# Bias rows and position rows of the later stacked operands loaded ahead of the first stacking transfer

**Trace summary.** One profiled execution on the slowest core, in us unless ns is written; L12 is line 12 of the kernel. 1 busy time (PEld: TensorE's weight loads), 2 busy tenths in 40 slices (PEclk: granted clock), 3 DMA queues, 4 the chain that ended last, 5 costly groups with the idle time before them and its releaser, 6 DMA issues.

```text
span 182.4 us, 3978 instructions; the slowest of 8 cores (181.2 to 182.5 us)
## 1 busy us (share of the span) xinstructions
PE 165.5 (91%) x1365; PEld 134.4 (74%) x1365; DVE 134.2 (74%) x351; ACT 117.2 (64%) x302; POOL 99.5 (55%) x138
## 2 busy tenths in 40 slices
PE   7978989989979888889999999999895999999972
PEld 6768866758757657568769878788785788888862
DVE  0898977998799988979745577869799745557451
ACT  2756894867846645465787867585670667777680
POOL 1375764853784874004666843968240385554482
PEclk9999999999999999999999999999998799999998
DMA  4845568593049000000000000000001000000002
GB/s 123 197 131 136 141 160 226 149 221 133 22 110 266 10 7 0 5 0 0 2 5 0 0 4 2 0 0 4 0 0 57 2 0 4 0 0 2 0 4 59
DMA packets 10748, 9.95 MB, mean 55 GB/s; under 512 B 1808, under 2 KB 10320, under 8 KB 10320
## 3 DMA queue, kind: packets, MB, share of 16 engines
q1 hardware_dynamic: 10032, 9.20, 19.4%
q10 hardware_dynamic: 696, 0.49, 0.8%
HBM read 5.99 MB, written 0.52 MB: 36 GB/s over the span
## 4 chain that ended last, share of the span: by engine, by line
PE 60%; DVE 18%; issue 8%; POOL 6%; ACT 6%; DVEq 0%; ACTq 0%; POOLq 0%
PE pY L994 11%; PE pV L994 4%; PE pV L911 4%; PE pV L798 4%; DVE mx L667 3%; PE pH L981 3%; PE pS L868 3%; PE pT L897 3%; PE pX L791 3%; POOL xw L474 3%; PE pH L983 3%; PE pH L982 3%; PE pU L983 2%; PE pU L981 2%; PE pU L982 2%
## 5 line engine op out<-in xcount | busy, mean ns | idle before, releaser
L474 POOL TENSOR_TENSOR xw<-qr,xw 128x512 f32<-128x512 f32 x18 | 23.1, 1284 | 35.5 <-ACT qr L585 18.0
L994 PE MATMUL pY<-w_d,xn1T 128*128 128x128 f32 x216 | 28.9, 277 | 0.6 <-ACT kr L583 0.5
L994 PEld LDWEIGHTS pY<-w_d,xn1T 128*128 128x128 f32 x216 | 27.3, 192 | 2.8 <-issue 1.7
L771 DVE SCALAR_TENSOR_TENSOR th<-th,pH 128x512 f32<-128x512 f32 x27 | 18.5, 684 | 13.2 <-ACT th L567 12.9
L474 POOL TENSOR_TENSOR xw<-kr,xw 128x512 f32<-128x512 f32 x17 | 21.9, 1287 | 8.4 <-ACT kr L583 6.6
L667 DVE TENSOR_REDUCE mx<-pS 128x4 f32<-128x512 f32 x32 | 21.9, 684 | 4.2 <-PE pS L868 4.1
L527 ACT ACTIVATE PT<-pT 128x512 f32<-128x512 f32 x32 | 19.1, 597 | 8.6 <-PE pT L897 6.8
L583 ACT ACTIVATE qr<-pY,comb 128x128 f32<-128x128 f32 x64 | 18.3, 372 | 6.0 <-PE pY L994 5.9
L567 ACT ACTIVATE th<-pH 128x512 f32<-128x512 f32 x27 | 16.3, 604 | 8.3 <-PE pH L983 8.1
L777 DVE SCALAR_TENSOR_TENSOR xn1T<-th,pU 128x512 f32<-128x512 f32 x27 | 18.5, 686 | 1.3 <-PE pY L994 0.4
L897 PE MATMUL pT<-stacks 120*128 120x128 bf16 x128 | 15.1, 219 | 0.7 <-ACT PT L527 0.6
(11 more groups left out here) (183 smaller groups left out, 417.3 us busy)
## 6 DMA issues: line engine op xcount, KB each, us to landing
stacks<-split SPq DMA_DIRECT2D x24, 128.0 KB
gate_raw<-gate_dram SPq DMA_DIRECT2D x1, 1152.0 KB, 8.1
up_raw<-up_dram SPq DMA_DIRECT2D x1, 1152.0 KB, 9.1
w_d<-down_dram SPq DMA_DIRECT2D x1, 1152.0 KB, 7.6
xl<-x_dram SPq DMA_DIRECT2D x4, 128.0 KB, 5.0
ctxs<-ctxT_dram SPq DMA_DIRECT2D x1, 480.0 KB, 7.4
stacks<-bias_rows_dram SPq DMA_DIRECT2D x3, 128.0 KB
out_dram<-xw SPq DMA_DIRECT2D x1, 256.0 KB, 2.7
```

Of the source, the lines that this page charges most:

```text
L474: pool.tensor_tensor(so_far, yw[i % 2], so_far, ALU.add).then_inc(s.acc_ok, 1)
L771: dve.scalar_tensor_tensor(act_a[:, i % 2, :], th[:, i % 2, :], 1.0, H_BANK[SECOND[i]][:, :], ALU.add, ALU.mult).then_inc(s.a_ok, 1)
L994: last = pe.matmul(Y_BANK[SECOND[i]][:, q * SEQ:(q + 1) * SEQ], gb[:, i % 2, q * SEQ:(q + 1) * SEQ], w_d[:, e, :], start=True, stop=True)
```

**Old kernel.**

| | before |
|---|---|
| time, median of 3 runs | 184.8 us (184.57 to 185.0) |
| span of the profiled execution | 182.4 us, slowest of 8 cores (181.2 to 182.5) |
| TensorE matmul busy | 165.5 us (91%) |
| VectorE busy | 134.2 us (74%) |
| ScalarE busy | 117.2 us (64%) |
| GpSimd busy | 99.5 us (55%) |
| chain that ended last | PE 60%, DVE 18%, issue 8%, POOL 6%, ACT 6% |
| DMA queue with all loads | 9.20 MB, 19.4% of 16 engines |

**Computes.**

```python
x = x + _L0_attn_ref(_layernorm(x), wq, wk, wv, out_w, out_b)
#   scores = q @ k.T / sqrt(8) + slopes[h] * (k_pos - q_pos); causal mask; softmax; @ v; @ out_w.T + out_b
x = x + _L0_xattn_ref(_layernorm(x), ctx_1024, ctx_1024, _lenS2, _lenS2, W, b)
#   scores = Q @ K.T / sqrt(128); where(qpos >= len & kpos >= len, -1e13); softmax; @ V; @ W.T + b
x = x + _L0_ffn_ref(_layernorm(x), router_w, bias, gate_w, up_w, down_w, sh_gate_w, sh_up_w, sh_down_w)
#   routed = sum over picked experts of weight * (silu(x @ gate) * (x @ up)) @ down, plus the shared experts
```

**Change tried.** SyncE's program is written as a table of steps. LB is the bias rows of a quarter, LR the row block, ST one stacking transfer (six to a quarter), LG, LU and LD the expert weights, LC and LL context, lengths and late constants. LB.1, LR and LB.2 now stand ahead of ST.0; before, LB.1 and LR stood behind ST.5, and LB.2 behind ST.11. The other steps keep their order and their waits. ScalarE's program gains a branch for stacking steps that its table never uses.

```diff
--- before.py
+++ after.py
@@ -112,6 +112,11 @@
     F.20 F.21 F.22 F.23 F.24 F.25 F.26 F.27 F.28 F.29 F.30 F.31 F.32 F.33 F.34
 """)
 
+SYNC_ORDER = steps("""
+    LX.0 LM.0 LX.1 LQ.0 LK.0 LB.0 LX.2 LX.3 LC.0 LL.0 LR.0 LB.1 LB.2 ST.0 ST.1 ST.2 ST.3 ST.4 ST.5 ST.6 ST.7 ST.8 ST.9 ST.10 ST.11 LG.0 ST.12 ST.13 ST.14 ST.15 ST.16 ST.17
+    LU.0 ST.18 ST.19 ST.20 ST.21 ST.22 ST.23 LD.0 O.0
+""")
+
 SECOND = [i >= ALL_E and i % 2 for i in range(CHUNKS * ALL_E)]
 
 
@@ -334,49 +339,51 @@
 
             fill(engine_copy, i // (2 * FILLS), i // FILLS % 2, i % FILLS)
 
+        def stack(engine, i):
+
+            h, (q, k) = i // len(PAIRS), PAIRS[i % len(PAIRS)]
+            if h >= BUFFERS:
+                engine.wait_ge(s.t_ps, (h - BUFFERS + 1) * QUARTER_UNITS)
+            engine.wait_ge((s.q0_ok, s.q1_ok, s.q2_ok)[q], h + 1)
+            engine.wait_ge((s.k0_ok, s.k1_ok, s.k2_ok)[k], h + 1)
+            two = split[:, h % 2, PARTS - 1 - q:PARTS + k + 1:k + q + 1, :]
+            engine.dma_start(stacks[h][group_rows(PAIRS.index((q, k)))], two).then_inc(s.stack_in[h], 16)
+
         @block.sync
         def _(sp):
-            def bias(h):
-                sp.dma_start(stacks[h][group_rows(BIAS_GROUP)], bias_rows).then_inc(s.stack_in[h], 16)
-
-            def stack(h):
-
-                if h >= BUFFERS:
-                    sp.wait_ge(s.t_ps, (h - BUFFERS + 1) * QUARTER_UNITS)
-                for (q, k), q_ok, k_ok in zip(PAIRS, (s.q0_ok, s.q0_ok, s.q1_ok, s.q1_ok, s.q0_ok, s.q2_ok), (s.k0_ok, s.k1_ok, s.k0_ok, s.k1_ok, s.k2_ok, s.k0_ok)):
-                    sp.wait_ge(q_ok, h + 1)
-                    sp.wait_ge(k_ok, h + 1)
-                    two = split[:, h % 2, PARTS - 1 - q:PARTS + k + 1:k + q + 1, :]
-                    sp.dma_start(stacks[h][group_rows(PAIRS.index((q, k)))], two).then_inc(s.stack_in[h], 16)
-
-            def load(h):
-                sp.dma_start(xl[:, quarter(h), :], x_c[h]).then_inc(s.x_in[h], 16)
-
-            load(0)
-            sp.dma_start(mask_sb[:, :, :], mask_rows).then_inc(s.mask_in, 16)
-            load(1)
-            sp.dma_start(q_sb[:, FIRST_Q:], q_side[:, FIRST_Q:]).then_inc(s.qb_in, 16)
-            sp.dma_start(k_sb[:, FIRST_K:], k_side[:, FIRST_K:]).then_inc(s.kb_in, 16)
-            bias(0)
-            load(2)
-            load(3)
-            sp.dma_start(len_i[:, :], lens.unsqueeze(0).broadcast_to([128, BATCH])).then_inc(s.c_in, 16)
-            sp.dma_start(ctxs[:, :, :], ctxT.rearrange("b d k -> d b k")).then_inc(s.c_in, 16)
-            sp.dma_start(late_sb[:, :], late).then_inc(s.late_in, 16)
-
-            stack(0)
-            bias(1)
-            sp.dma_start(rows_sb[:, :], rows.unsqueeze(0).broadcast_to([128, rows.shape[0]])).then_inc(s.rows_in, 16)
-            stack(1)
-            bias(2)
-            sp.dma_start(gate_raw[:, :, :], gate).then_inc(s.gate_in, 16)
-            stack(2)
-            sp.dma_start(up_raw[:, :, :], up).then_inc(s.up_in, 16)
-            stack(3)
-            sp.dma_start(w_d[:, :, :], down).then_inc(s.down_in, 16)
-
-            sp.wait_ge(s.acc_ok, ALL_E)
-            sp.dma_start(out_c[0], x2[:, 0:NB, :]).then_inc(s.out_ok, 16)
+            def load(i):
+                sp.dma_start(xl[:, quarter(i), :], x_c[i]).then_inc(s.x_in[i], 16)
+
+            for step, i in SYNC_ORDER:
+                if step == "LX":
+                    load(i)
+                if step == "LM":
+                    sp.dma_start(mask_sb[:, :, :], mask_rows).then_inc(s.mask_in, 16)
+                if step == "LQ":
+                    sp.dma_start(q_sb[:, FIRST_Q:], q_side[:, FIRST_Q:]).then_inc(s.qb_in, 16)
+                if step == "LK":
+                    sp.dma_start(k_sb[:, FIRST_K:], k_side[:, FIRST_K:]).then_inc(s.kb_in, 16)
+                if step == "LB":
+                    sp.dma_start(stacks[i][group_rows(BIAS_GROUP)], bias_rows).then_inc(s.stack_in[i], 16)
+                if step == "LC":
+                    sp.dma_start(len_i[:, :], lens.unsqueeze(0).broadcast_to([128, BATCH])).then_inc(s.c_in, 16)
+                    sp.dma_start(ctxs[:, :, :], ctxT.rearrange("b d k -> d b k")).then_inc(s.c_in, 16)
+                if step == "LL":
+                    sp.dma_start(late_sb[:, :], late).then_inc(s.late_in, 16)
+                if step == "LR":
+                    sp.dma_start(rows_sb[:, :], rows.unsqueeze(0).broadcast_to([128, rows.shape[0]])).then_inc(s.rows_in, 16)
+                if step == "LG":
+                    sp.dma_start(gate_raw[:, :, :], gate).then_inc(s.gate_in, 16)
+                if step == "LU":
+                    sp.dma_start(up_raw[:, :, :], up).then_inc(s.up_in, 16)
+                if step == "LD":
+                    sp.dma_start(w_d[:, :, :], down).then_inc(s.down_in, 16)
+                if step == "ST":
+                    stack(sp, i)
+                if step == "O":
+                    sp.wait_ge(s.acc_ok, ALL_E)
+                    sp.dma_start(out_c[0], x2[:, 0:NB, :]).then_inc(s.out_ok, 16)
+
             sp.wait_ge(s.last_ok, 1)
             sp.dma_start(out_c[1][:, 0:QB], x2[:, NB:NB + QB, :]).then_inc(s.out_ok, 16)
             sp.wait_ge(s.out_ok, 16 * (CHUNKS + 1))
@@ -502,6 +509,8 @@
                 if step == "B3":
                     act.wait_ge(s.rk_ok, h + 1)
                     copy(parts(h, 1, 0), kr[:, half(h)], s.k0_ok)
+                if step == "ST":
+                    stack(act, i)
                 if step == "A4":
                     act.wait_ge(s.qrest_ok, h + 1)
                     copy(parts(h, 0, 1), qr[:, half(h)], s.q1_ok)
```

**Estimate beforehand.** VectorE was taken to set the pace between 6 and 26 us. Issue gain 0, 0 to 0.5 us lost, 0 to 0.3 us gained in quieter queues: net about 0, so 184.8 us, range 184.1 to 185.6 us.

**Outcome.** The kernel now needs 2.5% more time.

The changed kernel takes 189.59 us (median of 5 runs), against 184.8 us before: 1.025 times the time, with a 95% interval of 1.0226 to 1.0275. One of the five runs, of 203.79 us, had a whole die at a lower granted clock and is left out of the ratio. The forecast was 184.8 us, so the result lies outside the range, on its slow side.

What follows compares the result with a forecast made beforehand.

Steps and rivals of the forecast that it cites:

- Three early issues fit in SyncE's pause, and the issue time gained behind is worth 0.: SyncE's queue: issues of 0.51 to 0.70 us fit a 5.27 us gap; removing 0.69 + 0.51 us later gains about 0.
- 392 KB takes 2 to 2.5 us, fills the idle gap, and the stacking starts up to 0.5 us later.: DMA engines, idle from around 12 to about 13.5 us: moved traffic fills the gap, first stacking transfers lose 0 to 0.5 us.
- The operand had landed by the first score matmul, and slack meets the delay.: TensorE at 21.59 us: operand already there, so a 0.5 us delay is met mostly by that slack and VectorE.
- 0 to 0.3 us gained in quieter queues.: DMA queues at the tail of the stacking: the moved traffic no longer competes there, gaining 0 to 0.3 us.
- The strongest way to the other side: Early blocks drain slowly on few DMA engines, delaying the whole first operand by 1 us: 185.7 us; chance of slower 0.28.

**Why the prediction was wrong.**

The main cause: 392 KB of loads (two bias blocks and the row block) were put into the DMA queue ahead of the six stacking transfers of the first quarter, and had not drained when these were issued, so that the first stacked operand landed late, at 22.31 to 25.55 us in place of 20.61 to 21.62 us. The first score matmul starts 0.8 to 3.9 us later than before, depending on the core. On the cores that wait longest TensorE's clock falls as well, and the slowest core sets the time: 189.59 us against 184.8 us. That it is the traffic ahead is shown: with the same loads early and once more in their old places the kernel took 189.88 us. That its amount matters is shown by six orders (KB ahead, time):

| ahead of the first stacking transfer | KB | us | ratio |
|---|---|---|---|
| row block | 136 | 184.93 | 1.000 |
| two bias blocks | 256 | 185.84 | 1.004 |
| row block, one bias block | 264 | 186.62 | 1.008 |
| three bias blocks | 384 | 189.66 | 1.027 |
| row block, two bias blocks (the change) | 392 | 189.59 | 1.025 |
| the same, bias blocks in 1 KB packets | 392 | 189.87 | 1.027 |

Point by point:

- **"Three early issues fit in SyncE's pause, and the issue time gained behind is worth 0."** Right for the first stacking issue: it comes at 11.8 to 12.5 us on all cores, as soon as its data is there. Wrong in its silence on the rest: SyncE is held at the sixth issue, 0.88 to 2.64 us in place of 0.62 us, with the additional loads queued ahead. Whether that hold adds to the delay or only goes with it, no run here separates.
- **"392 KB takes 2 to 2.5 us, fills the idle gap, and the stacking starts up to 0.5 us later."** This is the step that failed: the delay of the first operand, put at 0 to 0.5 us, was 0.8 to 3.9 us at the first score matmul. Its own figures gave more than 0.5 us: 2 to 2.5 us of traffic less an idle gap of 1.5 us leave 0.5 to 1 us, and at the 140 GB/s that it names for the time behind, 392 KB take 2.8 us. The gap was read from core 0, which moved 9 GB/s from 12 to 13.5 us; core 3 still moved 60 GB/s there. That 136 KB cost nothing fits the gap (about 1 us at 140 GB/s, an estimate), and so does a loss that begins near 260 KB. And the traffic ran slower than assumed. From 10 to 14 us core 0 moved (198 - 119) x 4 = 316 KB more than before and core 3 only 192 KB more. On core 3 the last packet of the early loads started at 16.0 us, 2.3 us later than the last load ahead of stacking did before, and the stacking traffic that followed moved at 101 GB/s, against 144 GB/s before, at the same busy share of the engines (0.55 and 0.57). By these figures (an estimate) the late drain makes about 2.3 us of its 3.9 us; the slower stacking and the 0.5 us by which the core was behind at its first stacking issue are left for the rest, and why the stacking ran slower stays open.
- **"The operand had landed by the first score matmul, and slack meets the delay."** This was read from core 0 alone. On core 3 of the kernel before, TensorE already waited 0.57 us for that transfer, so there was no slack at the operand, and none at VectorE either: its second score matmul followed 1.2 us after the first without a wait. On the other cores VectorE's slack is real and small: on the four whose clock stayed up, 0.6 to 0.8 us of the delay is gone by the 196th matmul (core 4: 1.61 us later at the first score matmul, 0.81 us later there).
- **What was left out: the clock.** In the changed kernel the four cores that wait 1.15 to 1.58 us keep a granted clock of 1.00, its level of 2.4 GHz; the four that wait 2.13 to 4.04 us fall to the half, 1.2 GHz, for 3.4 or 6.8 us. From the first score matmul to the end, the four cores that keep it take 159.4 to 159.6 us. Cores 5 and 6, with 3.4 us at the lower level, take 160.6 us, and core 3, with 6.8 us, 161.5 us (core 7 has a second such stretch near 145 us and takes 161.3 us). So 3.4 us at the lower level cost about 1.2 us and 6.8 us about 2.1 us, and the slowest core goes from 3.9 to 5.9 us late. With 20 more filler matmuls across the wait, core 6 started its scores 0.63 us later and ended 0.6 us sooner at full clock, again 1.2 us apart. That the time of the whole kernel falls with the filler wasn't shown: it took 189.06 us, 1.014 to 1.028 times the kernel before, and the changed kernel's interval lies within that. The page "TensorE: Matmul & The Clock Gate" of the Trainium skill, section "What's actually happening", says that the throttled state is the default and recent activity releases it; the trace of the changed kernel agrees, as the clock falls there inside the idle wait or up to 1.5 us behind it. The length of the wait alone doesn't decide: with the loads repeated in their old places a core waited 2.54 us and kept 1.00 from 20 to 32 us, and with half of the context moved back a core waited 1.64 us and had 0.86.
- **"0 to 0.3 us gained in quieter queues."** Not there: no core gains anything between 27 and 131 us.
- **The strongest way to the other side was named rightly**, as early blocks that drain slowly and delay the first operand by 1 us, and priced too low, at 185.7 us. The middle of the eight cores is about 1.9 us late, the slowest 3.9 us, and the clock comes on top. That the blocks drain on few DMA engines was a part of it that fell, as the next paragraph tells.

The reason first held after the result also fell, that the bias blocks, as 8 packets of 16 KB each, block half of the DMA engines. Cut into 1 KB packets they cost 2.7% all the same (189.87 us).

The order in the queue fits the page "DMA: Bandwidth & Descriptors" of the Trainium skill, section "Queues, rings and completion order": SyncE's queue is one ring on each of the same 16 DMA engines, and each engine takes its descriptors in ring order. By that rule a transfer that is put ahead is paid by whatever is queued behind it; the trace agrees, with 9.16 us from the sixth stacking issue to its landing on the slowest core, against 6.1 us before.

Three things stay open. Why the cores drain so differently, with the same program and bytes, no run here shows; it isn't one core's fault, as in four executions of the changed kernel the slowest was core 3, 7, 2 and 0. Why the stacking runs at a lower rate once the early loads are through isn't shown either. And with 240 KB of the context moved behind the sixth stacking transfer, so that only 152 KB more than before stood ahead, the kernel still took 188.31 us, more than the table would give. There the cores with a wait of 0.8 us or more had 267 to 343 KB of earlier loads not yet started when stacking began, and the others 16 to 173 KB; in the kernel before it was 0 to 83 KB, in the changed kernel 215 to 523 KB. That backlog and the wait go together only loosely: in the changed kernel the core with 523 KB waited 2.13 us and the one with 434 KB 4.04 us.

**What to carry to other kernels.**

A load that "fits in an idle gap" of the issuing queue must also fit in the idle gap of the DMA engines, which is shorter: here 5 us of free SyncE but 1.5 us of idle engines. Size it against the transfer that the next stage waits for, on the core where that transfer lands last and not on a typical one, and don't expect a cost in proportion: nothing at 136 KB, a core late now and then at about 260 KB, the full loss at 384 KB. If TensorE is what waits, price the clock too: a late operand of 3.9 us cost 5.9 us.

**What the runs showed that was not expected.**

- Loads that cost 0.0% and 0.4% alone cost 2.5% together.
- The stacking transfers, five of six in packets of 512 bytes, keep the DMA engines at a share of only 0.57 on core 3 before and 0.55 in the changed kernel. A backlog doesn't raise it, so it isn't worked off, and the same share moved 101 GB/s in place of 144 GB/s.
- Issuing can itself block: the sixth stacking issue took 2.64 us and the row block's 2.71 us on the slowest core, against 0.62 and 0.65 us on that core before.
- Eight cores with the same program and bytes landed the same operand between 22.31 and 25.55 us; in the kernel before they lay within 20.61 and 21.62 us. A backlog widens the spread, and a kernel timed by its slowest core pays for the spread.
